# The copy of the transposed attention context out of PSUM, on ScalarE instead of VectorE

## Chip, cores and metric

The kernel runs on all 8 cores of one Trainium2 chip. Each core computes one of the 8 sequences by itself; the cores exchange nothing. The metric is the device time of one execution in microseconds (us), that of the slowest core.

## What is computed

One transformer layer on x of shape (8, 2048, 1024): attention with random features (16 heads of 64, 64 features), residual and layer norm, then an FFN with an expert chosen per sequence, residual and layer norm.

```python
q = split_heads(x @ Wq.T + bq); k = split_heads(x @ Wk.T + bk); v = split_heads(x @ Wv.T + bv)
logits = einsum('bhld,hdf->bhlf', k, W0) - 0.5 * sum(k * k, -1)
alpha  = softmax over all (l, f) of logits
N = einsum('bhlf,bhld->bhfd', alpha, v);  D = sum(alpha, over l)
phi = softmax(einsum('bhld,hdf->bhlf', q, W0), -1)
out = einsum('bhlf,bhfd->bhld', phi, N) / (einsum('bhlf,bhf->bhl', phi, D) + 1e-6)
x2  = layernorm(x + out.reshape(B, L, 1024) @ Wo.T + bo)
# FFN: base linear plus down/relu/up/conv of the one expert with the least loss,
# the loss being computed from the means of x2 and x2*x2 over the sequence
out = layernorm(x2 + x2 @ base_W.T + base_b + y_expert(x2))
```

## The kernel before

All data of a core stay in SBUF as bf16; sums are built in PSUM. Every instruction is put by hand into the queue of one engine in program order, with counting semaphores between the engines ("pe" counts TensorE's, "sc" ScalarE's, "ve" VectorE's). An engine runs its queue in order, so whatever stands behind a waiting instruction waits too. Loads that convert f32 to bf16 are issued from POOL's queue, also in order.

The stages are: K, V and Q products (to about 235 us), the features of K and the sums N and D (`p4_...`, to about 305 us), then the stretch this study is about (305 to 508 us), the choice of the expert, and the FFN with the output.

In the stretch, 16 row tiles of 128 tokens (`lt`) go through a software pipeline of 20 steps `s` (the loop over `range(LT + 4)` near the end of the stretch). In step `s` these are issued, in this order:

- `p5_A(s)`: TensorE multiplies the features with N and D (L646), into three banks in turn; VectorE takes reciprocals of the denominators (L658); ScalarE scales 16 pieces of 128x64 into the context tile in `axD` (L669, L675).
- `p5_B_mm(s-1)`: TensorE transposes the context tile, 8 blocks of 128x128, into bank 3 (L689, L692). The bank is single, so it first waits for the copy that emptied it, and for `p5_A`'s scalings.
- `p5_B_evac(s-1)`: one copy of 128x1024 bf16 from bank 3 to one of two slots in `axD` (L701), before by VectorE. This is the part that the diff moves. It waits for the transposes and for the products that read the slot two tiles ago.
- `p5_C_mm(s-2)`: TensorE multiplies the transposed tile with Wo and adds the bias (L716, L719), 18 products into banks 4 and 5.
- `p5_C_ln(s-3)`: layer norm of a tile: VectorE `bn_stats` and `bn_aggr` (L746, L748, L751), ScalarE Ln and Exp (L754, L757), VectorE the shift `nmr` (L760), ScalarE two normalising writes to `axA` (L765, L769).
- `p5_CW(s-2)`: VectorE adds the residual x from `xtok` to banks 4 and 5 (L730, L733), into `iostg`. Then POOL's queue issues the `xtok` load for four tiles later (L736), which waits for that add.
- `p5_D(s-4)`: TensorE transposes the normalised tile (L780, L783), VectorE copies it to `axC` (L789) and does up to two `bn_stats` for the FFN's means (L799).

In steps 2, 4, 6, 8, 10 and 12 an `emit_me(e)` follows: 16 products of an expert's conv weights with its up weights (L458, L461), each half copied out by ScalarE (L465). They wait for the loads `wct` (2 MB, L438) and `wuaug` (L440) of that expert, and the loads for the next expert wait for these products, since there is one buffer. All experts must be multiplied because the choice isn't known yet.

After step 19 VectorE finishes the means (L799, L844) and TensorE starts the FFN's first products (L875). Copies elsewhere that serve for comparison are L568 (ScalarE, exponentials of a 128x512 tile with a bias per partition) and L964 (ScalarE, a copy of 128x512 with constant bias and scale).

Of the kernel before, what the change touches and what calls it, by code (L numbers as in the profile page):

```python
# [9 lines left out]
AF = mybir.ActivationFunctionType  # L10
# [32 lines left out]
def build_program(dbg=()):  # L43
# [34 lines left out]
    with ExitStack() as ctx:  # L78
# [48 lines left out]
        pbb = [p.bitcast(BF16) for p in pb]  # L127
# [11 lines left out]
        def em(eng, fn):  # L139
            opsq[eng].append(fn)  # L140
# [3 lines left out]
        def wait(eng, key, v):  # L144
            if v and v > 0:
                SCHED.append(("wait", eng, key, v))
                em(eng, lambda e, s=SEM[key], v=v: e.wait_ge(s, v))

        def emi(eng, build, inckey=None, n=1):
            if inckey is None:  # L150
                SCHED.append(("op", eng, None, 0))
                em(eng, build)
                return None
            cnt[inckey] += n
            SCHED.append(("op", eng, inckey, n))
            em(eng, lambda e, b=build, s=SEM[inckey], n=n: b(e).then_inc(s, n))
            return cnt[inckey]
# [149 lines left out]
        for i in range(32):  # L307
            lt, oh = divmod(i, 2)
# [219 lines left out]
        for c in range(C):  # L528
# [10 lines left out]
            for lb in range(4):  # L539
# [6 lines left out]
                for j in range(4):  # L546
                    lt = lb * 4 + j
# [13 lines left out]
                if lb == 0 and c >= 1:  # L561
# [7 lines left out]
                                                   scale=1.0), "sc")  # L569
# [5 lines left out]
            for lb in range(4):  # L575
                wait("tensor", "sc", ek_sc[(c, lb)])
                for j in range(4):
                    lt = lb * 4 + j
# [45 lines left out]
        num_sc, ctxt_ve, x2t_ve, x2_sc, wo_pe, trb_pe = {}, {}, {}, {}, {}, {}  # L624
# [53 lines left out]

        def p5_B_mm(lt):
            if lt - 1 in ctxt_ve:  # L680
                wait("tensor", "ve", ctxt_ve[lt - 1])
            for c in range(C):
                wait("tensor", "sc", num_sc[lt * C + c])
                src = axD[:, AXD_CTX + (lt % 2) * 1024 + c * 128:
                          AXD_CTX + (lt % 2) * 1024 + c * 128 + 128]
                if c == C - 1:
                    trb_pe[lt] = emi("tensor",
                                     lambda t, o=pbb[3][:, c * 128:c * 128 + 128],
                                     a=src: t.transpose(o, a, identb_s[:]), "pe")  # L689
                else:  # L690
                    emi("tensor", lambda t, o=pbb[3][:, c * 128:c * 128 + 128],
                        a=src: t.transpose(o, a, identb_s[:]))  # L692

        def p5_B_evac(lt):
            wait("vector", "pe", trb_pe[lt])
            if lt - 2 in wo_pe:
                wait("vector", "pe", wo_pe[lt - 2])
            ctxt_ve[lt] = emi("vector", lambda v,
                              o=axD[:, AXD_CTXT + (lt % 2) * 1024:
                                    AXD_CTXT + (lt % 2) * 1024 + 1024],  # L700
                              a=pbb[3][:, 0:1024]: v.tensor_copy(o, a), "ve")  # L701

        def p5_C_mm(lt):
            wait("tensor", "ve", ctxt_ve[lt])
            mark = 0
            if lt - 1 in cw_sc:
                wait("tensor", "ve", cw_sc[lt - 1])
            for oh in range(2):
                bank = pb[4 + oh]
                for kc in range(C):  # L710
                    lhs = axD[:, AXD_CTXT + (lt % 2) * 1024 + kc * 128:
                              AXD_CTXT + (lt % 2) * 1024 + kc * 128 + 128]
                    rhs = wg[:, 8192 + kc * 1024 + oh * 512:
                             8192 + kc * 1024 + oh * 512 + 512]
                    emi("tensor", lambda t, o=bank[:, 0:512], a=lhs, b=rhs,
                        st=(kc == 0): t.matmul(o, a, b, start=st, stop=False))  # L716
                mark = emi("tensor", lambda t, o=bank[:, 0:512], a=onesrow_s[:],
                           b=rows3b[0:1, 1024 + oh * 512:1024 + oh * 512 + 512]:
                           t.matmul(o, a, b, start=False, stop=True), "pe")  # L719
            wo_pe[lt] = mark  # L720
# [82 lines left out]
        for s in range(LT + 4):  # L803
            if s < LT:
                p5_A(s)
            if 1 <= s <= LT:
                p5_B_mm(s - 1)
                p5_B_evac(s - 1)
            if 2 <= s <= LT + 1:
                p5_C_mm(s - 2)  # L810
            if 3 <= s <= LT + 2:
                p5_C_ln(s - 3)
            if 2 <= s <= LT + 1:
                p5_CW(s - 2)
            if 4 <= s <= LT + 3:
                p5_D(s - 4)
            if s in (2, 4, 6, 8, 10, 12, 14, 16):
                emit_me_next()
# [104 lines left out]
        for e in range(E):  # L923
            emi("scalar", lambda sc, e=e: sc.activation(
                mid128[:, e * 128:e * 128 + 128], identb_s[:], AF.Identity,
                bias=0.0, scale=maskbc[:, e:e + 1]),
# [12 lines left out]
        for e in range(E):  # L939
            dwe = axD[:, AXD_DW + e * 512:AXD_DW + e * 512 + 512]  # L940
            emi("tensor", lambda t, o=pb[3][:, 0:512],
                a=mid128[:, e * 128:e * 128 + 128], b=dwe,
# [7 lines left out]
        for oh in range(2):  # L950
            bank = pb[4] if oh == 0 else pb[7]
            for e in range(E):
                if oh == 0 and e == E - 1:
# [4 lines left out]
                    a=mid128[0:65, e * 128:e * 128 + 65], b=mall_e,  # L958
# [57 lines left out]
        for lt in range(LT):  # L1016
# [7 lines left out]
            for oh in range(2):  # L1024
                bank = b0 if oh == 0 else b1
                if lt > 0:
                    for kc in range(C):
# [10 lines left out]
                                       a=axB[0:65, AXB_H + lt * 128:  # L1038
                                             AXB_H + lt * 128 + 128],
# [27 lines left out]
            if lt - 2 in o_sd:  # L1067
                wait("scalar", "so0" if lt % 2 == 0 else "so1", o_sd[lt - 2])
            emi("scalar", lambda sc, o=iostg[:, (lt % 2) * 1024:(lt % 2) * 1024 + 512],
                a=b0[:, 0:512], b=nmr, r=rstd:  # L1070
                sc.activation(o, a, AF.Identity, bias=b, scale=r))
            o_sc[lt] = emi("scalar", lambda sc,
                           o=iostg[:, (lt % 2) * 1024 + 512:(lt % 2) * 1024 + 1024],
                           a=b1[:, 0:512], b=nmr, r=rstd:
# [141 lines left out]
```

How the kernel before makes its waits and increments, by code:

```python
        def wait(eng, key, v):  # L144
            if v and v > 0:
                SCHED.append(("wait", eng, key, v))
                em(eng, lambda e, s=SEM[key], v=v: e.wait_ge(s, v))
# [1 line left out]
        def emi(eng, build, inckey=None, n=1):  # L149
            if inckey is None:
                SCHED.append(("op", eng, None, 0))
                em(eng, build)
                return None
            cnt[inckey] += n
            SCHED.append(("op", eng, inckey, n))
            em(eng, lambda e, b=build, s=SEM[inckey], n=n: b(e).then_inc(s, n))
            return cnt[inckey]
```

## Time and profile before

| | |
|---|---|
| median of 2 runs | 624.72 us (623.38 to 626.05) |
| profiled execution | 628.55 us |
| its span on the slowest core (core 5) | 627.0 us |
| spans of the 8 cores | 611.1 to 627.0 us (core 4: 613.5) |
| busy, share of the span | TensorE 77%, VectorE 40%, ScalarE 37%, POOL 4% |
| mean granted TensorE clock, core 5 | 0.885 of full |

The profiled execution is one more run of the same program; its own time and its span differ by what lies around the first and last instruction. All rows below are of the slowest core unless they say otherwise. A granted clock of 1.00 is 2.4 GHz for TensorE, 0.50 is 1.2 GHz. ScalarE's and VectorE's instructions overlap with their neighbours, so that the time from one start to the next is what one takes of the queue, and is shorter than the duration listed.

### The profile page before, as it was taken

How to read it: one execution, taken by the hardware profiler on the slowest of the kernel's cores; microseconds unless marked ns; L12 is line 12 of the kernel's file. 1: busy time of each engine (PE TensorE's matmuls, PEld its weight loads, DVE VectorE, ACT ScalarE, POOL GpSimd, SP SyncE). 2: the span in 40 equal slices, each digit the busy share in tenths (PEclk: the TensorE clock that was granted, in tenths of full speed). 3: DMA queues.
4: the chain of work that ended last, by engine and by line, in shares of the span. 5: the costliest groups of instructions: out<-in, count | busy, mean ns of one | idle time of the engine just before them, and what ended most of it. 6: DMA issues, size and time to landing. Idle time of an engine off the chain costs nothing.

```text
span 627.0 us, 8634 instructions; the slowest of 8 cores (611.1 to 627.0 us)
## 1 busy us (share of the span) xinstructions
PE 482.5 (77%) x2799; PEld 238.4 (38%) x2799; DVE 253.5 (40%) x638; ACT 233.0 (37%) x736; POOL 26.7 (4%) x54
## 2 busy tenths in 40 slices
PE   0689999998788767876678468597697468898984
PEld 0234444444444436756324234243343233233331
DVE  3000024445666563223205053353557760355553
ACT  0124310004665663343527064363455311333333
POOL 2020000000000000000201011011000000000000
PEclk9989999999999997585878598686889876999998
DMA  7659542007000007062599485675818000022222
GB/s 99 112 101 157 97 80 53 1 1 135 1 2 1 2 2 134 11 109 45 77 158 160 93 154 91 128 132 80 160 28 201 1 1 1 33 101 101 101 101 100
DMA packets 10428, 49.26 MB, mean 79 GB/s; under 512 B 1917, under 2 KB 3072, under 8 KB 7889
## 3 DMA queue, kind: packets, MB, share of 16 engines
q0 software_dynamic: 6864, 38.12, 35.5%
q1 hardware_dynamic: 3522, 10.60, 4.5%
q8 instruction: 24, 0.39, 0.3%
q14 instruction: 18, 0.15, 0.1%
HBM read 77.38 MB, written 9.45 MB: 138 GB/s over the span
## 4 chain that ended last, share of the span: by engine, by line
PE 48%; DMA 22%; DVE 12%; ACT 11%; issue 6%; POOL 1%; DVEq 0%; ACTq 0%; POOLq 0%
DMA scr<-wuaug 16%; PE pb L322 8%; PE pb L461 7%; PE pb L281 6%; PE pb L1033 5%; PE pb L356 4%; DMA axA<-xT 4%; ACT scr L392 2%; ACT scr L397 2%; PE pb L583 2%; PE pb L553 2%; DMA wg<-wk 2%; PE pb L415 1%; PE pb L1002 1%; DVE scr L535 1%
## 5 line engine op out<-in xcount | busy, mean ns | idle before, releaser
L392 ACT ACTIVATE scr<-pb,mxb 128x64 bf16<-128x64 f32 x128 | 42.2, 329 | 94.7 <-DVE mxb L387 94.7
L281 PE MATMUL pb<-axA,wg 128*128 128x512 bf16 x224 | 57.1, 397 | 24.8 <-DMA axA<-xT 23.8
L461 PE MATMUL pb<-wg,scr 128*65 128x512 bf16 x112 | 41.9, 536 | 39.8 <-DMA scr<-wuaug 32.9
L716 PE MATMUL pb<-wg,axD 128*128 128x512 bf16 x256 | 62.3, 387 | 5.7 <-DVE iostg L733 5.1
L1033 PE MATMUL pb<-wg,axC 128*128 128x512 bf16 x240 | 56.7, 378 | 7.3 <-ACT iostg L1075 7.3
L356 PE MATMUL pb<-axA,wg 128*128 128x512 bf16 x224 | 53.6, 379 | 1.0 <-DVE axC L329 1.0
L322 PE MATMUL pb<-wg,axA 128*128 128x512 bf16 x224 | 53.6, 379 | 0.0
L669 ACT ACTIVATE axD<-pb,ddbuf 128x64 bf16<-128x64 f32 x128 | 46.7, 384 | 15.8 <-DVE ddbuf L658 15.3
L675 ACT ACTIVATE axD<-pb,ddbuf 128x64 bf16<-128x64 f32 x128 | 47.3, 390 | 0.0
L286 ACT ACTIVATE axD<-pb,smallsb 128x512 bf16<-128x512 f32 x32 | 22.0, 687 | 60.8 <-PE pb L278 60.8
L281 PEld LDWEIGHTS pb<-axA,wg 128*128 128x128 bf16 x224 | 22.6, 102 | 54.0 <-issue 30.2
L397 ACT ACTIVATE scr<-pb,mxb 128x64 bf16<-128x64 f32 x128 | 42.7, 334 | 0.0
L465 ACT CAST scr<-pb 65x512 bf16<-65x512 f32 x16 | 9.3, 582 | 78.8 <-PE pb L458 69.0
L461 PEld LDWEIGHTS pb<-wg,scr 128*65 128x65 bf16 x112 | 14.9, 146 | 62.1 <-issue 58.9
L360 DVE TENSOR_SCALAR scr<-pb,smallsb 128x512 bf16<-128x512 f32 x32 | 24.0, 751 | 30.5 <-PE pb L353 30.5
L716 PEld LDWEIGHTS pb<-wg,axD 128*128 128x128 bf16 x256 | 23.1, 99 | 34.5 <-issue 12.6
L329 DVE TENSOR_TENSOR axC<-pb,bvbc 128x512 bf16<-128x512 f32 x32 | 22.1, 691 | 32.6 <-PE pb L319 32.6
L1033 PEld LDWEIGHTS pb<-wg,axC 128*128 128x128 bf16 x240 | 22.4, 97 | 33.7 <-issue 10.0
L568 ACT ACTIVATE scr<-pb,shftcol 128x512 bf16<-128x512 f32 x32 | 21.9, 687 | 34.6 <-PE pb L556 34.6
L553 PE MATMUL pb<-w0pb,axD 128*128 128x128 bf16 x128 | 24.7, 274 | 12.3 <-DVE scr L535 10.0
L322 PEld LDWEIGHTS pb<-wg,axA 128*128 128x128 bf16 x224 | 21.8, 98 | 26.6 <-issue 0.4
L658 DVE RECIPROCAL ddbuf<-pb 128x6 f32<-128x6 f32 (+1 forms) x48 | 6.8, 173 | 58.3 <-PE pb L646 58.1
(170 smaller groups left out, 740.6 us busy)
## 6 DMA issues: line engine op xcount, KB each, us to landing
wg<-wct POOLq DMA_DIRECT2D x8, 2048.0 KB, 16.0
out<-iostg SPq DMA_DIRECT2D x16, 512.0 KB, 2.6
axA<-xT POOLq DMA_DIRECT2D x4, 1024.0 KB, 13.3
wg<-wk POOLq DMA_DIRECT2D x2, 1024.0 KB, 10.3
wg<-wv POOLq DMA_DIRECT2D x1, 2048.0 KB, 28.3
wg<-wq POOLq DMA_DIRECT2D x1, 2048.0 KB, 14.5
wg<-wo POOLq DMA_DIRECT2D x1, 2048.0 KB, 15.9
xstg<-xtok POOLq DMA_DIRECT2D x8, 256.0 KB, 10.9
```

What stands on the lines that cost most here:

```text
L281: st=(kc == 0): t.matmul(o, a, b, start=st, stop=False))
L322: st=(kc == 0): t.matmul(o, a, b, start=st, stop=False))
L356: st=(kc == 0): t.matmul(o, a, b, start=st, stop=False))
L360: v.tensor_scalar(o, a, b, None, ALU.add), "ve")
L392: sc.activation(o, i_, AF.Exp, bias=b, scale=1.0))
L397: sc.activation(o, i_, AF.Exp, bias=b, scale=1.0), "sc")
L461: st=(kc == 0): t.matmul(o, a, b, start=st, stop=False))
L553: t.matmul(o, a, b, start=True, stop=False))
L669: sc.activation(o, i_, AF.Identity, bias=0.0, scale=r))
L675: sc.activation(o, i_, AF.Identity, bias=0.0, scale=r), "sc")
L716: st=(kc == 0): t.matmul(o, a, b, start=st, stop=False))
L1033: st=(kc == 0): t.matmul(o, a, b, start=st, stop=False))
```

## The change

The copy `p5_B_evac` goes from VectorE's queue to ScalarE's, as an activation of kind Identity with constant bias and scale. The two waits on it in TensorE's queue change from VectorE's semaphore to ScalarE's. The waits of the copy itself are the same, now in ScalarE's queue.

```diff
         def p5_B_mm(lt):
             if lt - 1 in ctxt_ve:
-                wait("tensor", "ve", ctxt_ve[lt - 1])
+                wait("tensor", "sc", ctxt_ve[lt - 1])
             for c in range(C):
                 wait("tensor", "sc", num_sc[lt * C + c])
...
         def p5_B_evac(lt):
-            wait("vector", "pe", trb_pe[lt])
+            wait("scalar", "pe", trb_pe[lt])
             if lt - 2 in wo_pe:
-                wait("vector", "pe", wo_pe[lt - 2])
-            ctxt_ve[lt] = emi("vector", lambda v,
+                wait("scalar", "pe", wo_pe[lt - 2])
+            ctxt_ve[lt] = emi("scalar", lambda sc,
                               o=axD[:, AXD_CTXT + (lt % 2) * 1024:
                                     AXD_CTXT + (lt % 2) * 1024 + 1024],
-                              a=pbb[3][:, 0:1024]: v.tensor_copy(o, a), "ve")
+                              a=pbb[3][:, 0:1024]:
+                              sc.activation(o, a, AF.Identity, bias=0.0,
+                                            scale=1.0), "sc")
 
         def p5_C_mm(lt):
-            wait("tensor", "ve", ctxt_ve[lt])
+            wait("tensor", "sc", ctxt_ve[lt])
```

## Rows read from the trace of the kernel before

**Rows 1.** The chain that ended last, in time: start us, us, what.
```profile
384.55 16.93 DMA scr<-wuaug
...
401.71 3.17 PE pb L461 x7
...
410.83 15.36 DMA scr<-wuaug
```

**Rows 2.** Timeline, TensorE, slowest core: start us, us, engine, line, operation [idle before].
```profile
324.32 1.88 PE L461 MATMUL pb<-wg,scr 128*65 128x512 bf16 x7 [3.38 <-DMA scr<-wuaug]
...
351.83 1.46 PE L461 MATMUL pb<-wg,scr 128*65 128x512 bf16 x3 [8.36 <-DMA scr<-wuaug]
```

**Rows 3.** Timeline, TensorE, core 4.
```profile
316.52 1.67 PE L461 MATMUL pb<-wg,scr 128*65 128x512 bf16 x7 [0.39 <-DMA scr<-wuaug]
```

**Rows 4.** Timeline, ScalarE, the last steps.
```profile
467.56 0.31 ACT L669 ACTIVATE axD<-pb,ddbuf 128x64 bf16<-128x64 f32 x1 [2.24 <-DVE ddbuf L658]
...
470.52 0.42 ACT L675 ACTIVATE axD<-pb,ddbuf 128x64 bf16<-128x64 f32 x1
470.72 0.41 ACT L754 ACTIVATE lnst<-lnst,epscol 128x1 f32<-128x1 f32 x1
...
471.78 0.81 ACT L765 ACTIVATE axA<-iostg,lnst 128x512 bf16<-128x512 f32 x1 [0.36 <-DVE lnst L760]
472.50 0.80 ACT L769 ACTIVATE axA<-iostg,lnst 128x512 bf16<-128x512 f32 x1
...
480.03 0.80 ACT L769 ACTIVATE axA<-iostg,lnst 128x512 bf16<-128x512 f32 x1
484.77 0.29 ACT L754 ACTIVATE lnst<-lnst,epscol 128x1 f32<-128x1 f32 x1 [3.94 <-DVE lnst L751]
```

**Rows 5.** Timeline, VectorE, the last steps.
```profile
463.54 0.16 DVE L760 SCALAR_TENSOR_TENSOR lnst<-lnst 128x1 f32<-128x1 f32 x1 [1.38 <-ACT lnst L757]
464.23 0.69 DVE L730 TENSOR_TENSOR iostg<-pb,scr 128x512 f32<-128x512 f32 x1 [0.53 <-PE pb L719]
...
467.23 0.31 DVE L658 RECIPROCAL ddbuf<-pb 128x6 f32<-128x6 f32 x3
467.45 0.66 DVE L701 COPY axD<-pb 128x1024 bf16<-128x1024 bf16 x1
...
471.52 0.16 DVE L760 SCALAR_TENSOR_TENSOR lnst<-lnst 128x1 f32<-128x1 f32 x1 [1.91 <-ACT lnst L757]
471.77 0.69 DVE L730 TENSOR_TENSOR iostg<-pb,xstg 128x512 f32<-128x512 f32 x1
...
474.76 0.30 DVE L658 RECIPROCAL ddbuf<-pb 128x6 f32<-128x6 f32 x3
...
482.49 0.68 DVE L701 COPY axD<-pb 128x1024 bf16<-128x1024 bf16 x1
483.08 0.69 DVE L746 BATCH_NORM_STATS2 lnst<-iostg 128x6 f32<-128x512 f32 x1
...
491.74 0.69 DVE L730 TENSOR_TENSOR iostg<-pb,scr 128x512 f32<-128x512 f32 x1 [0.51 <-PE pb L719]
```

**Rows 6.** Timeline, TensorE, the last steps.
```profile
471.48 0.97 PE L692 MATMUL pb<-identb_s,axD 128*128 128x128 bf16 x7
...
473.20 1.89 PE L716 MATMUL pb<-wg,axD 128*128 128x512 bf16 x8 [0.63 <-DVE iostg L733]
```

**Rows 7.** Groups by line: shapes, count, busy us, mean ns, idle before.
```profile
L701 DVE COPY axD<-pb 128x1024 bf16<-128x1024 bf16 x16 | 10.8, 676 | 3.0 <-PE pb L689 3.0
...
L568 ACT ACTIVATE scr<-pb,shftcol 128x512 bf16<-128x512 f32 x32 | 21.9, 687 | 34.6 <-PE pb L556 34.6
...
L964 ACT ACTIVATE axB<-pb 128x512 bf16<-128x512 f32 x1 | 0.6, 598 | 3.9 <-PE pb L944 3.9
```

**Rows 8.** Busy time by engine in one stretch of the last steps.
```profile
core 5: us, PE busy (x) PEld busy (x) DVE busy (x) ACT busy (x) POOL busy (x), PEclk, DMA share, GB/s
...
473.60:481.20 7.60, 5.58 (x36) 2.56 (x35) 5.49 (x14) 5.29 (x20) 0.00 (x0) 1.00 0.95 237
```

**Rows 9.** Timeline, POOL's issues of the loads.
```profile
384.03 0.53 POOL L438 DMA_DIRECT2D wg<-wct  x1 [10.08 <-PE pb L646]
...
398.40 0.53 POOL L736 DMA_DIRECT2D scr<-xtok  x1 [7.21 <-DVE iostg L733]
...
425.11 0.53 POOL L736 DMA_DIRECT2D xstg<-xtok  x1 [7.01 <-DVE iostg L733]
```

## The prediction

> **What bounds the kernel now.** The copy in question sits in the merged stretch that computes the attention output, the first layer norm and the FFN's weight products together, from about 305 to 508 us of a span of 627.0. I read first the chain of waits in order of time. In it, up to 459 us, the pieces alternate: a `wct`/`wuaug` load of 15 to 17 us, then TensorE's 16 products of `emit_me` on what has landed, then the next load [rows 1]. So in this part the end is set by DMA and by the products at the half clock (seven of them take 3.17 us), not by VectorE or ScalarE. TensorE's own rows say how much room the rest has: on the slowest core TensorE stood idle for 3.38 us before the first load of this stretch had landed [rows 2]; there are six such waits on that core, up to 8.36 us long, and this is the shortest. Core 4, whose span is 13.5 us shorter, has only 0.39 us at its first [rows 3].
>
> After 459 us there is no more load to wait for and the last steps (my count: 13 to 19, one row tile of 128 tokens entering each) run as fast as the engines hand work to each other. Here the rows of ScalarE and VectorE must be laid side by side [rows 4, 5]. In step 14 the reciprocals end and ScalarE starts its 16 scalings at 467.56; they follow each other at some 0.197 us (467.56 to 470.72 is 3.16 us for 16), although each is listed with up to 0.42 us, because they overlap. Ln starts at 470.72, right behind them, Exp follows, VectorE's `nmr` comes at 471.52, the residual adds at 471.77, then the copy to `axC` and two `bn_stats`, and at 474.76 the next reciprocals. The loop from the reciprocals at 467.23 to those at 474.76 is 7.53 us. It is ScalarE's queue that releases `nmr`; VectorE stood idle 1.91 us for it. The old copy (467.45, L701) and the two `bn_stats` behind it lie wholly beside ScalarE's scalings. TensorE isn't the bound in this loop: its products L716 waited 0.63 us for VectorE's add at 473.20 [rows 6], and longer in the next step.
>
> **The change, part by part.**
>
> *Removed from VectorE:* 16 copies of 128x1024 bf16 out of PSUM at 0.676 us, 10.8 us in all [rows 7]. In the steps where VectorE then waits for ScalarE anyway this gives nothing. It gives something in the one step where the copy is still there and the scalings are not, step 16: L701 at 482.49, `bn_stats` at 483.08, and Ln at 484.77 is one that waited for VectorE (3.94 us, released by L751) [rows 4, 5]. Gain 0.59 us, the start of one to the start of the next.
>
> *Added to ScalarE:* 16 copies of the same shape with constant bias and scale. The trace has none of 1024 columns. The nearest row is L964, 128x512 with constant bias, 598 ns [rows 7]. The slope comes from two forms with one per-partition operand: 128x512 in 687 ns [rows 7] and an isolated 128x64 in 0.31 us [rows 4], so (687 - 310) / 448 = 0.84 ns a column. 598 + 512 x 0.84 = 1.03 us. What it takes of the queue is less, since neighbours overlap by 0.09 us (L765 lasts 0.81 and L769 starts 0.72 later [rows 4]): 0.94, and I take 0.95. Bounds: 0.5 if ScalarE read this tile two elements at a time (0.60 less the overlap), 1.5 if it cost two halves of the slow kind (2 x 0.80, from L765 and L769, less the overlap).
>
> The Trainium skill, Perfetto Trace Analysis, section Optimizing Scalar/DVE Operations, speaks against this move: an operation that either engine can do is faster on VectorE where that has a performance mode, and handing it to ScalarE may pay where VectorE is saturated. Here VectorE was busy 5.49 of 7.60 us [rows 8], which is not saturated, and the trace agrees on the price so far as it shows it (0.676 us on VectorE against 0.598 on ScalarE for half the columns).
>
> *Where the 0.95 us lie.* On ScalarE `p5_B_evac(s-1)` stands behind the 16 scalings of `p5_A(s)` and ahead of Ln, Exp and the two normalising writes of `p5_C_ln(s-3)`. Queued behind it are thus Ln, Exp, so VectorE's `nmr`, and by VectorE's order the residual adds, the `axC` copy, the `bn_stats` and the next step's reciprocals, for which ScalarE itself waits. It also delays `xtok` loads on POOL's queue, which wait for the adds. Step by step, on the slowest core:
> - Step 13: `nmr` at 463.54 had slack; the adds started only at 464.23, released by TensorE (0.53 us idle) [rows 5]. New: 463.54 + 0.95 + 0.25 (the step from `nmr` to adds, 471.52 to 471.77) = 464.74, so +0.51.
> - Step 14: whole loop through ScalarE: +0.95. Step 15: the same, +0.95.
> - Step 16: no scalings left. The copy on ScalarE starts when the normalising writes of step 15 are done (480.03 + 0.80 + 2.41 = 483.2) and is over by 484.2; Ln comes at 484.77 + 2.41 - 0.59 = 486.6, so it is covered by 2.4 us. VectorE's saving: -0.59.
> - Steps 17 to 19 have no such copy; they move as a whole.
> Sum 0.51 + 0.95 + 0.95 - 0.59 = 1.82, so +1.8. With the bounds of the copy: 0.5 gives 0.06 + 0.5 + 0.5 - 0.59 = +0.5, and 1.5 gives 1.06 + 1.5 + 1.5 - 0.59 = +3.5.
>
> *TensorE's new waits.* `p5_B_mm(s)` now waits for a copy that follows `p5_A(s)`'s scalings, for which it waited already. In step 15 it started at 471.48; new: 470.72 + 0.22 + 0.51 + 0.95, about 472.4, its 8 transposes end near 473.6, and the products behind it wait for the add until 473.20 + 1.46 = 474.7 [rows 6]. Covered by 1.1 us; without that cover it would cost up to 0.95 a step. In the part bound by DMA each pair of steps starts with idle engines, so the same arithmetic shifts TensorE's last work ahead of the wait by about 0.5 us, against 3.38 and more of idle time: nothing on the slowest core, at most 0.3 on core 4, which has 13.5 us to spare. The second `xtok` load of a pair starts 1.46 us later on POOL; it is used four steps on: nothing.
>
> So the profiled execution would go from 628.55 (span 627.0, 1.55 around it) to 630.4. The median of the runs shown is 624.72, 3.8 below that execution; the same +1.8 on it gives 626.5 us. A measurement of this kernel can tell about 2%, 12.5 us, from no change.
>
> **Rivals.**
>
> *Faster: the load chain gets shorter.* The second `xtok` load of a pair is issued 13.85 us after the `wuaug` load in one period (398.40 against 384.55, which then took 16.93) and 14.28 in a later one (425.11 against 410.83, 15.36) [rows 1, 9]. If `xtok` traffic holds back the tail of `wct`, a start 1.46 us later moves some of it behind the landing. Five periods have such a pair. If half of the shift were returned, 5 x 0.73 = 3.7 us: 624.7 + 1.8 - 3.7 = 622.8. It decides from 0.4 us a period. For it: late issue goes with short loads. Against: one queue serves both in order, and the later periods may be shorter for another reason.
>
> *Slower by the clock.* With the loop at 8.5 instead of 7.5 us TensorE is less busy; if its clock fell from 2.4 to 1.2 GHz in the tail, where it now reads 1.00 throughout with TensorE busy 5.58 of 7.60 us [rows 8], the 18 products of a step would take 18 x 3.17 / 7 = 8.2 us (a product of 512 columns at the half clock, from the seven that take 3.17 [rows 1]) instead of 18 x 1.89 / 8 = 4.3 [rows 6]. Step 17, where VectorE waits for them (491.74 [rows 5]), would pay 3.9, and steps 15 and 16 about 1 each: 626.5 + 6 = 632.5. Against: TensorE already has its pauses in this window, 2 of 7.60 us, without a fall.
>
> *Faster through the issue of the loads.* If VectorE's copy, which stands within a microsecond or so of each issue of `wct`, holds back what POOL does for that load, then each of the six loads after the change lands up to 0.68 us earlier, 4 us in sum: 624.7 + 1.8 - 4 = 622.5. Against it is that POOL's issues last 0.53 us each, whatever runs on VectorE beside them [rows 9]. The Trainium skill, SBUF — State Buffer, section Who interferes with whom, has such a rule: a VectorE operation in a two-port mode keeps GpSimd, and with it the writing of DMA descriptors, waiting.
>
> **How the numbers follow.** Forecast 0.60; the shorter load chain 0.22; the clock 0.08; the port 0.03; 0.07 for what I don't see (among it a cost of this copy beyond my bounds). Three executions of the unchanged kernel lie between 623.38 and 628.55, so 3 us on either side are noise. The range reaches from 620.0 (the faster cases less noise) to 632.5 (the dear copy, or the clock). Faster by over 2% 0.02, within 0.94, slower 0.04: no case but the unseen reaches 12.5 us.
>
> **What would show it.** Right: a copy on ScalarE near 1.03 us; VectorE's `nmr` idle time up by some 0.9 us in steps 14 and 15; the stretch from the last `emit_me` product to the 16 products of L875 longer by about 2 us; and from the adds of step 13 (464.23) to those of step 17 (491.74) [rows 5], 27.5 us now, longer by 1.3; TensorE's waits for loads no shorter than before by more than 1 us. Wrong: a copy under 0.7 us, loads landing a microsecond sooner in each period, a TensorE clock below 1.00 in steps 13 to 16, or TensorE waiting for ScalarE's copy ahead of its transposes with nothing behind it to cover.

## The result and the profile after

The changed kernel took 630.37 us (median of 11 runs) against 623.89 for the kernel before (median of 10): ratio 1.0105, 95% interval 1.0073 to 1.0136, so about 6.5 us longer, 4.6 to 8.5. Run once more in the second batch below it gave 1.0087, 1.0055 to 1.0119. That is inside the range predicted and within 2%, but clear of zero and three and a half times the +1.8 us forecast. All ratios here compare undisturbed executions only: in some executions, whatever the kernel, the cores of one die show a lower clock and the time is some per cent longer. The profiled execution took 630.35 us, span 628.8 on core 4, the slowest.

I cut every core's execution at two places: the end of the last product of `emit_me`, and the start of the first product of the FFN (L875 before, L877 after; the change moves the lines behind it by two, and the kernels of the experiments move them further). The part between is the "tail". On core 4 after the change the cuts are in these rows of TensorE's timeline:

```profile
455.30 0.63 PE L458 MATMUL pb<-wg,scr 128*65 128x512 bf16 x1
...
472.06 1.89 PE L718 MATMUL pb<-wg,axD 128*128 128x512 bf16 x8 [0.86 <-DVE iostg L735]
...
478.50 1.04 PE L692 MATMUL pb<-identb_s,axD 128*128 128x128 bf16 x7 [1.54 <-ACT lnst L756]
...
480.86 3.51 PE L718 MATMUL pb<-wg,axD 128*128 128x512 bf16 x8 [1.20 <-DVE iostg L735]
...
503.85 1.44 PE L877 MATMUL pb<-wg,axC 128*128 128x512 bf16 x3 [2.33 <-DVE mstat L801]
```

455.30 + 0.63 = 455.93, and 503.85 - 455.93 = 47.92 us. The same two cuts on all cores, in the one profiled execution of each kernel:

| | tail, mean of 8 cores (each core) | from the FFN's first product to the end | up to the last `emit_me` product, mean |
|---|---|---|---|
| before | 44.0 (43.6 to 45.1) | five cores 119.5 to 119.7, three 124.1 to 124.5 | 452.8 |
| after | 48.0 (47.0 to 49.1) | four cores 120.0 to 120.6, four 124.5 to 124.9 | 450.2 |
| after, run again | 47.9 (46.5 to 49.0) | four cores 120.0 to 121.0, four 124.4 to 124.8 | 451.3 |

So 4.0 us come from the tail and, on the quicker kind of core, 0.8 from behind it (0.4 on the slower kind), against an interval that begins at 4.6. The part bound by loads, where 12 of the 16 copies stand, shows no loss; its mean lies between 448.9 and 452.8 us for the kernels of this study, without order, but for one (454.7), of which more below.

ScalarE's timeline of core 4, the rows that answer to [rows 4]:

```profile
468.47 0.42 ACT L675 ACTIVATE axD<-pb,ddbuf 128x64 bf16<-128x64 f32 x1
468.66 1.14 ACT L702 ACTIVATE axD<-pb 128x1024 bf16<-128x1024 bf16 x1
469.57 0.42 ACT L756 ACTIVATE lnst<-lnst,epscol 128x1 f32<-128x1 f32 x1
...
480.51 1.00 ACT L702 ACTIVATE axD<-pb 128x1024 bf16<-128x1024 bf16 x1
484.29 0.29 ACT L756 ACTIVATE lnst<-lnst,epscol 128x1 f32<-128x1 f32 x1 [2.78 <-DVE lnst L753]
```

The copy (L702) starts at 468.66, right behind the scalings, and Ln at 469.57: it takes 0.91 us of the queue, listed with 1.14 because it overlaps its neighbours; the one with idle time behind it (480.51) lasts 1.00. VectorE's timeline, answering to [rows 5]:

```profile
461.93 0.16 DVE L762 SCALAR_TENSOR_TENSOR lnst<-lnst 128x1 f32<-128x1 f32 x1 [3.27 <-ACT lnst L759]
462.17 0.69 DVE L732 TENSOR_TENSOR iostg<-pb,scr 128x512 f32<-128x512 f32 x1
...
465.17 0.31 DVE L658 RECIPROCAL ddbuf<-pb 128x6 f32<-128x6 f32 x3
465.39 0.66 DVE L748 BATCH_NORM_STATS2 lnst<-iostg 128x6 f32<-128x512 f32 x1
...
470.38 0.16 DVE L762 SCALAR_TENSOR_TENSOR lnst<-lnst 128x1 f32<-128x1 f32 x1 [3.42 <-ACT lnst L759]
470.62 0.69 DVE L732 TENSOR_TENSOR iostg<-pb,xstg 128x512 f32<-128x512 f32 x1
...
473.62 0.31 DVE L658 RECIPROCAL ddbuf<-pb 128x6 f32<-128x6 f32 x3
...
478.83 0.16 DVE L762 SCALAR_TENSOR_TENSOR lnst<-lnst 128x1 f32<-128x1 f32 x1 [3.42 <-ACT lnst L759]
479.42 0.69 DVE L732 TENSOR_TENSOR iostg<-pb,xstg 128x512 f32<-128x512 f32 x1 [0.43 <-issue]
...
487.08 0.69 DVE L732 TENSOR_TENSOR iostg<-pb,scr 128x512 f32<-128x512 f32 x1 [1.94 <-PE pb L721]
```

`nmr` now waits 3.42 us for ScalarE where it waited 1.91, and comes every 8.45 us (461.93, 470.38, 478.83) where the loop took 7.53. Of the 1.51 us of added waiting 0.92 are the longer loop; the other 0.59 are the time that VectorE no longer spends on the copy. No copy stands behind the reciprocals any more (465.39 is `bn_stats`), and nothing is gained by it. Two rows are new. At 479.42 the adds start 0.43 us idle "issue", that is VectorE waited for nothing that the profile shows. At 487.08 they wait 1.94 us for TensorE (L721). The reason stands in TensorE's rows above: the 8 products at 480.86 took 3.51 us, those at 472.06 took 1.89. TensorE paused for 1.54 and 1.20 us just before. The stretches of that core:

```profile
core 4: us, PE busy (x) PEld busy (x) DVE busy (x) ACT busy (x) POOL busy (x), PEclk, DMA share, GB/s
...
472.50:477.00 4.50, 4.46 (x25) 1.81 (x23) 2.81 (x9) 3.05 (x16) 0.00 (x0) 1.00 0.96 228
477.00:481.00 4.00, 1.30 (x9) 0.90 (x10) 1.74 (x4) 3.55 (x8) 0.00 (x0) 0.97 0.98 253
481.00:485.00 4.00, 4.00 (x11) 1.21 (x10) 3.01 (x7) 1.01 (x3) 0.00 (x0) 0.60 0.37 94
485.00:489.00 4.00, 2.87 (x20) 1.30 (x18) 2.06 (x5) 1.52 (x2) 0.00 (x0) 1.00 0.00 0
```

The granted clock was 1.00, fell, was 0.60 on average from 481 to 485 and came back. On the slowest core of the kernel before (core 5) the 8 products of the same step (16) ran at 1.00:

```profile
480.74 1.89 PE L716 MATMUL pb<-wg,axD 128*128 128x512 bf16 x8 [1.90 <-DVE iostg L733]
```

### The profile page after: what moved, and what is told of

Read it like the earlier page. It is cut to its first block, busy times and chain, and to the rows that moved or that the text cites. A ratio compares the mean times of both kernels' runs of the same rounds, so it can differ in the third digit from the quotient of the medians.

```text
span 628.8 us, 8634 instructions; the slowest of 8 cores (611.7 to 628.8 us)
## 1 busy us (share of the span) xinstructions
PE 477.3 (76%) x2799; PEld 233.5 (37%) x2799; DVE 243.3 (39%) x622; ACT 247.7 (39%) x752; POOL 26.8 (4%) x54
## 4 chain that ended last, share of the span: by engine, by line
PE 47%; DMA 23%; DVE 11%; ACT 10%; issue 6%; POOL 1%; DVEq 0%; ACTq 0%; POOLq 0%
DMA scr<-wuaug 13%; PE pb L322 8%; PE pb L281 6%; PE pb L461 5%; PE pb L1035 5%; DMA xstg<-xtok 4%; PE pb L356 4%; DMA axA<-xT 4%; ACT scr L392 2%; ACT scr L397 2%; PE pb L718 2%; PE pb L583 2%; PE pb L553 2%; DMA wg<-wk 1%; PE pb L415 1%
## 5 line engine op out<-in xcount | busy, mean ns | idle before, releaser
L718 PE MATMUL pb<-wg,axD 128*128 128x512 bf16 x256 | 64.5, 397 | 9.2 <-DVE iostg L735 6.4
L461 PE MATMUL pb<-wg,scr 128*65 128x512 bf16 x112 | 38.7, 503 | 40.5 <-DMA scr<-wuaug 33.6
L553 PE MATMUL pb<-w0pb,axD 128*128 128x128 bf16 x128 | 23.3, 264 | 12.8 <-DVE scr L535 10.0
```

Of the source, the lines that this page charges most:

```text
L553: t.matmul(o, a, b, start=True, stop=False))
```

## The experiments

Each kernel's tail was cut as above, in one profiled execution of it. Unless a line says otherwise the ratio is to the kernel before, over the same runs.

**First batch: where the loss is, and what makes it.**

The copy behind Exp instead of ahead of Ln, still on ScalarE:

```diff
+        def p5_C_ln(lt, hook=None):
...
             sc_r = emi("scalar", ... AF.Exp ...)
+            if hook is not None:
+                p5_B_evac(hook)
             wait("vector", "sc", sc_r)
...
-                p5_B_evac(s - 1)
+                if s < 3:
+                    p5_B_evac(s - 1)
...
-                p5_C_ln(s - 3)
+                p5_C_ln(s - 3, s - 1 if s <= LT else None)
```

> The copy stays on ScalarE but is queued behind Ln and Exp of the layer norm (ahead of the two normalising writes), so nmr on VectorE no longer waits for it. I call tail the time from the end of the last emit_me product to the start of the FFN's first products, mean of 8 cores: 44.0 us before, 48.0 with the change. Theory (the place in ScalarE's queue ahead of Ln costs 1.9 us and TensorE's longer pauses then drop its clock for some 2 more): tail back to 43.5 to 44.0 (VectorE's 0.6 us in step 16 are kept), no product group of 8 longer than 2 us in it, ratio to before 0.996 to 1.003. Rival (a copy on ScalarE costs by itself, through its length or TensorE's wait for it, wherever it stands): tail 46 to 48, ratio near 1.008.

Ratio 1.001 (0.9969 to 1.0051); tail 44.3 (five cores 43.8 to 44.1; three at 44.5, 44.9 and 45.5, each with a group of products at the lower clock). ScalarE and TensorE on core 0:

```profile
461.98 0.41 ACT L756 ACTIVATE lnst<-lnst,epscol 128x1 f32<-128x1 f32 x1
462.48 0.20 ACT L759 ACTIVATE lnst<-lnst 128x1 f32<-128x1 f32 x1
462.62 1.02 ACT L702 ACTIVATE axD<-pb 128x1024 bf16<-128x1024 bf16 x1
463.54 0.80 ACT L769 ACTIVATE axA<-iostg,lnst 128x512 bf16<-128x512 f32 x1
...
469.50 0.41 ACT L756 ACTIVATE lnst<-lnst,epscol 128x1 f32<-128x1 f32 x1
```

```profile
463.90 1.06 PE L692 MATMUL pb<-identb_s,axD 128*128 128x128 bf16 x7 [1.18 <-ACT axD L702]
...
465.10 1.89 PE L718 MATMUL pb<-wg,axD 128*128 128x512 bf16 x8
```

Ln comes every 7.52 us again. The copy is as long as in the changed kernel and still on ScalarE, and TensorE waits longer for it (1.18 us ahead of its transposes), but `nmr` doesn't. So neither the copy's length nor TensorE's wait made the loss; the place ahead of Ln did. The tail was still 0.3 us above the upper end of my 43.5 to 44.0. On core 0 `nmr` of step 16 does come 0.6 us sooner behind the adds of step 15 (5.56 us for 6.17 before). But those adds came 0.35 late behind an "issue" pause like the one above, and the adds of step 16 then waited 0.54 us for TensorE, which no undisturbed core did before.

The copies of tiles 0 to 11 on ScalarE and the others on VectorE, and the reverse:

```diff
+            on_sc = lt < 12        # the reverse: lt >= 12
+            q = "scalar" if on_sc else "vector"
-            wait("scalar", "pe", trb_pe[lt])
+            wait(q, "pe", trb_pe[lt])
...
```

> Copies of tiles 0 to 11 on ScalarE, 12 to 15 on VectorE as before. Theory (the part bound by loads hides it all): tail 44.0 us, time as before, ratio 0.997 to 1.003. Rival that the loads' chain gained 2 us (131.4 against 133.5 us from the first to the last emit_me of the steps, medians of 8 cores): ratio 0.995 to 0.998. Rival that the rest of the lost time was in the load-bound part: ratio 1.004 or more.

> Copies of tiles 12 to 15 on ScalarE, 0 to 11 on VectorE as before. Theory: the whole loss is here, tail 47.5 to 48.5 us, ratio 1.006 to 1.011. Rival (the loss came from the load-bound steps): tail under 46, ratio under 1.004.

Twelve copies in the load-bound steps: ratio 0.9989 (0.9949 to 1.0028), tail 44.2. The four of the tail: ratio 1.0038 (0.998 to 1.0097), which tells nothing by itself, and tail 47.1, which does: 47.1 to 47.7 on seven cores and 45.5 on core 7, the one core on which no group of products was slow. (This profile is of an execution of 638.77 us, whose cores 2 and 3 reached the tail only at 465 us, some 10 us later than any other; their tails are like the rest.) So a quarter of the copies makes three quarters and more of the loss, and three quarters of them, moved alone, none that can be measured. On core 7 the stretch from the last `emit_me` product to the adds of step 17 is 489.05 - 454.30 = 34.75 us, against 491.74 - 458.87 = 32.87 [rows 5] before:

```profile
453.92 0.38 PE L458 MATMUL pb<-wg,scr 128*65 128x512 bf16 x1
```

```profile
489.05 0.69 DVE L740 TENSOR_TENSOR iostg<-pb,scr 128x512 f32<-128x512 f32 x1 [0.51 <-PE pb L729]
```

That is 1.9 us for the four copies, with no fall of the clock. The load chain's gain of my second case isn't shown either way: an interval of 2.5 us on either side can hold it.

The change with 16 products that nobody reads, where TensorE pauses:

```diff
+        def fill(n):
+            for k in range(n):
+                emi("tensor", lambda t, k=k: t.matmul(
+                    pb[7][:, 0:512], wg[:, 8192 + k * 128:8192 + k * 128 + 128],
+                    wg[:, 8192 + k * 512:8192 + k * 512 + 512], start=True, stop=True))
...
+            if s == 15:
+                wait("tensor", "sc", me_sc[E - 1])
+            if 15 <= s <= 16:
+                fill(3 if s == 15 else 6)     # ahead of p5_B_mm(s - 1)
...
+            if 15 <= s <= 16:
+                fill(3 if s == 15 else 4)     # behind it
```

The wait only makes sure that ScalarE has read bank 7 before it is overwritten.

> The change as it is, plus 16 products of 128x512 whose result nobody reads (into the free bank 7), put where TensorE pauses in steps 15 and 16 (3 and 3, 6 and 4). They add work and take none away. Theory (about half of the tail's growth is TensorE's clock, which fell after those pauses): all product groups of 8 in the tail at 1.9 us, tail 45.8 to 46.5 against 48.0. Rival (the clock isn't set by these pauses, or was not what cost): tail 48 or longer by the products' own 0.2 us each.

Tail 46.3 on every core (46.1 to 46.5), 1.7 us less than without the added work. TensorE on core 0, where the group answering to the one at 480.86 above:

```profile
461.43 1.46 PE L808 MATMUL pb<-wg 128*128 128x512 bf16 x6
463.12 1.00 PE L692 MATMUL pb<-identb_s,axD 128*128 128x128 bf16 x7 [0.23 <-ACT lnst L756]
...
464.09 1.02 PE L808 MATMUL pb<-wg 128*128 128x512 bf16 x4
465.47 1.89 PE L718 MATMUL pb<-wg,axD 128*128 128x512 bf16 x8 [0.36 <-DVE iostg L735]
```

It takes 1.89 us. The ratio was 1.0008 (0.9968 to 1.0047). The tail has 2.3 us more than before, but behind it all eight cores took 120.3 to 120.9 us in this execution and none was of the slower kind: 120.6 in the mean for 121.4 before. Together 1.5 us, a ratio of 1.002, which fits. Whether the products had a part in that or the mix fell so by chance isn't shown. The tail is the surer measure: its eight values lie within 0.4 us.

**Second batch: controls, the dose, and the clock behind the tail.**

The kernel before with the same 16 products:

> The kernel before with the same 16 unread products at the same places of steps 15 and 16. Theory (there the clock hardly falls, so they have little to give): tail 43.6 to 44.6 us on all cores, also on the two or three that had 44.7 to 45.1 by a fall of the clock. Rival (such products shorten the tail by themselves, by another way than the clock): tail 42.5 or less, as much shorter than 44.0 as they made the changed kernel's.

One execution: tail 43.85 (43.6 to 44.2), 0.2 below the 44.0 without them and no core above 44.2; the six cores of the kernel before without a slow group had 43.8 in the mean. As expected; such products don't shorten the tail except by the clock. With them in both kernels the change costs 46.3 - 43.85 = 2.5 us of tail, so that of the 4.0 us without them 1.5 are the clock's.

The copy done twice:

```diff
+            if lt - 1 in ctxt_ve:
+                wait("scalar", "sc", ctxt_ve[lt - 1])
+            emi("scalar", lambda sc,
+                              o=scr[:, SCR_EK + (lt % 2) * 1024:
+                                    SCR_EK + (lt % 2) * 1024 + 1024],
+                              a=pbb[3][:, 0:1024]:
+                              sc.activation(o, a, AF.Identity, bias=0.0, scale=1.0))
             ctxt_ve[lt] = emi("scalar", ...)
```

> The change with each copy done twice on ScalarE (the first into a free place, unread). Theory (in steps 13, 14 and 15 every 0.9 us on ScalarE ahead of Ln lies on the path, in step 16 it is covered): tail longer by 3 x 0.9 = 2.7 us at a full clock, so 50.5 to 52.5 from 48.0 with the clock as it falls. Rival (what costs is the hand-over to another engine or TensorE's wait for it, not the time on ScalarE): tail 48 to 49.

One execution, tail 49.75: three cores 48.8 to 49.0, five 50.2 to 50.7. ScalarE on core 0:

```profile
459.36 1.14 ACT L704 ACTIVATE scr<-pb 128x1024 bf16<-128x1024 bf16 x1
460.26 1.15 ACT L710 ACTIVATE axD<-pb 128x1024 bf16<-128x1024 bf16 x1
...
468.71 1.14 ACT L704 ACTIVATE scr<-pb 128x1024 bf16<-128x1024 bf16 x1
```

The loop is now 468.71 - 459.36 = 9.35 us, 0.90 more than with one copy. The mean lies between my 50.5 and the rival's 49, so the tail alone doesn't decide; the loop does, for it grew by the whole second copy. All eight cores had a slow group of products in step 15. On the three at 48.8 to 49.0 the adds of steps 15 and 16 are 6.04 us apart, as with the clock held, so there the slow group lay beside the path: they are 2.5 above the 46.3 of a full clock, near three times 0.90. The five others had a second slow group in step 16 and have 1.4 more. My figure of 50.5 added a whole clock fall to all cores and was too high.

The kernel before with 11 unread products while the expert is chosen:

```diff
-        dbg_rawloss = pe_loss
+        fill(2)                        # behind the loss products
...
+        fill(2)                        # behind pe_mb
         wait("vector", "pe", pe_mb)
...
+        fill(7)                        # behind pe_bc2
```

> The kernel before plus 11 unread products of 128x512 into the free bank 7 where TensorE pauses while the expert is chosen (2, 2 and 7). From the start of the FFN's first products to the end the cores take either 119.6 or 124.5 us (3 of 8 cores before, 4 of 8 with the change), the longer ones with 16 products of the selection in 7.0 instead of 3.6 us. Theory (a clock that fell in that pause): all cores near 119.6 to 120.5, ratio to before 0.992 to 0.999, since the slowest core often is one of the slow kind. Rival (the two kinds have another cause): the same mix of 119.6 and 124.5, ratio 1.000 or above.

Ratio 0.9925 (0.9884 to 0.9966), and all eight cores 117.9 to 118.4 us behind the tail. The slower kind is gone, as expected; the rest is 1.4 below the faster kind of before, more than I expected (119.6 at the least). The two kinds, on the cores 4 and 1 of the changed kernel, then core 0 of this one:

```profile
515.72 3.57 PE L946 MATMUL pb<-axD,scr 128*128 128x512 bf16 x8 [1.94 <-ACT scr L926]
519.08 7.03 PE L962 MATMUL pb<-axB,scr 65*65 65x512 bf16 x16
```

```profile
503.57 3.21 PE L946 MATMUL pb<-axD,scr 128*128 128x512 bf16 x8 [1.94 <-ACT scr L926]
506.62 3.62 PE L962 MATMUL pb<-axB,scr 65*65 65x512 bf16 x16
```

```profile
505.20 1.69 PE L806 MATMUL pb<-wg 128*128 128x512 bf16 x7
507.21 1.89 PE L954 MATMUL pb<-axD,scr 128*128 128x512 bf16 x8 [0.33 <-ACT scr L934]
508.94 3.62 PE L970 MATMUL pb<-axB,scr 65*65 65x512 bf16 x16
```

The same 16 products of the selection take 7.03, 3.62 and 3.62 us. The 8 ahead of them take 3.57, 3.21 and 1.89: also the faster kind began at the lower clock. The granted clock over the 8 and then the 16 products was 0.50 and 0.50, 0.55 and 1.00, 1.00 and 1.00.

The changed kernel once more:

> The changed kernel once more, unedited, beside the others on one chip. Theory: tail 47.5 to 48.5 us, ratio to before 1.004 to 1.011 (4.8 us from the tail and behind it, more or less what the loads do). Rival (part of the 6.5 us was the draw of runs): ratio under 1.006.

Ratio 1.0087 (1.0055 to 1.0119), tail 47.9. The slowdown wasn't a draw of runs, though 5.4 us is as good a figure for it as 6.5.

**Third batch: the change with the clock held, and one copy alone.**

> The change plus both sets of unread products (16 in steps 15 and 16, 11 while the expert is chosen), so that TensorE's clock has no say behind the last load. Theory: tail 46.3 us, and 118.2 to 119.2 from the FFN's first products to the end; against the kernel before with its 11 products alone (44.2 and 118.2, ratio 0.9925) the change costs 2.1 to 3 us: ratio to before 0.994 to 0.999. Rival (the change costs something more elsewhere): ratio 1.000 or above.

Both `fill` edits on the changed kernel: ratio 0.9982 (0.9936 to 1.0029), tail 46.3 (46.1 to 46.4), 118.6 to 119.9 behind it, all inside what I expected but for that last 0.7. Against the kernel before with its 11 products the ratio is 0.6% more, 3.6 us with an uncertainty as large; from the cuts it is 46.3 - 44.2 + 0.8 = 2.9 (behind the tail 119.0 against 118.2 in the mean). So by the cuts the change costs also where TensorE's clock has no say; the ratio can't tell it from nothing.

The kernel before with only tile 15's copy on ScalarE (`on_sc = lt == 15`):

> The kernel before with only the copy of tile 15, that of step 16, on ScalarE. Theory (my term for step 16: VectorE's 0.6 us lie on the path there and ScalarE is free): undisturbed cores have a tail of 43.0 us, against 43.6 before. Rival (TensorE's products take over at once, or the hand-over eats it): 43.5 or more.

One execution: six cores 43.2 to 43.3, one 43.7, one 45.2 with a slow group. Against 43.6 a gain of 0.35 us, not 0.6; the result lies between what I expected and the rival. VectorE on core 3 shows where the rest went:

```profile
477.38 0.16 DVE L770 SCALAR_TENSOR_TENSOR lnst<-lnst 128x1 f32<-128x1 f32 x1 [1.89 <-ACT lnst L767]
...
483.19 0.16 DVE L770 SCALAR_TENSOR_TENSOR lnst<-lnst 128x1 f32<-128x1 f32 x1 [0.79 <-ACT lnst L767]
483.66 0.69 DVE L740 TENSOR_TENSOR iostg<-pb,scr 128x512 f32<-128x512 f32 x1 [0.31 <-PE pb L729]
```

`nmr` comes 5.81 us after the last one, where it took 6.41 before, but then the adds wait 0.31 us for TensorE's products.

> The kernel before with the copy of tile 15 on ScalarE and the 11 unread products while the expert is chosen: the version that the runs so far point to. Theory: tail 43.0 to 43.8 us, 118.2 behind it, ratio to before 0.989 to 0.996. Rival (tile 15 gives nothing): as the 11 products alone, 0.9925, which at this size can only be told by the tail.

Ratio 0.9862 (0.9796 to 0.9927); five cores with a tail of 43.2 to 43.6, three of 44.9 to 45.2; 117.9 to 118.5 behind it. The ratio is below the 0.989 that I expected, and the tail's mean, 44.0, above 43.8, for the three cores had a slow group. It is faster than the kernels before and after the change. That it is faster than the kernel with the 11 products alone isn't shown: the intervals overlap, and tile 15's third of a microsecond can't be told from the ratio.

## Why the prediction was right, and where it was not

The number lies in the range, in part by luck. The forecast itself, +1.8 us, covered less than a third of the 6.5; the range reached far enough because it also carried the dear copy and the fall of the clock, and of these the clock came, which I had given 0.08.

*What bounds the kernel, and that VectorE's relief is worth nothing:* right. The twelve copies in load-bound steps changed nothing that can be measured, and in the tail `nmr` waits for ScalarE.

*The price of the copy on ScalarE:* right, 0.91 us of the queue for the 0.95 taken from L964 and a slope. The Trainium skill, ScalarE: Activation LUTs, section What ACT_TABLE_LOAD costs, gives 186 ns plus 0.833 ns an element for constant operands. By that this copy would take 1.04 us, an estimate; the trace agrees, with 1.00 for the one that had idle time behind it.

*Steps 14 and 15:* right, 0.92 each for 0.95 (8.45 against 7.53).

*Step 13:* 0.51 was too little. The adds came 0.73 later, counted from the last `emit_me` product: 446.81 - 440.72 = 6.09 us on core 0 of the changed kernel with the clock held, 464.23 [rows 5] - 458.87 = 5.36 before. These are its adds and its last product, and then the last product of the kernel before:

```profile
446.81 0.69 DVE L732 TENSOR_TENSOR iostg<-pb,scr 128x512 f32<-128x512 f32 x1
```

```profile
440.14 0.58 PE L458 MATMUL pb<-wg,scr 128*65 128x512 bf16 x1
```

```profile
458.24 0.63 PE L458 MATMUL pb<-wg,scr 128*65 128x512 bf16 x1
```

With the last four copies alone moved it was 5.81, and 0.45 more is near what 0.91 in place of 0.95 gives by my arithmetic. The rest belongs to the twelve early copies: with them on ScalarE its scalings of step 13 start 0.28 us later behind the last `emit_me` product, alone too, where TensorE's products hide it. ScalarE on core 5 with tiles 0 to 11 moved, then before; these are 0.97 and 0.70 us behind that product:

```profile
444.03 0.31 ACT L669 ACTIVATE axD<-pb,ddbuf 128x64 bf16<-128x64 f32 x1 [0.30 <-PE pb L689]
```

```profile
459.57 0.31 ACT L669 ACTIVATE axD<-pb,ddbuf 128x64 bf16<-128x64 f32 x1
```

The kernel with each copy done twice has 0.69 again on five cores, so it isn't the early copies' time. Its cause stays open.

*Step 16:* the saving was 0.35 and not 0.59, because TensorE's products were late next, which I didn't price. And in step 15 the adds lost 0.35 us more to issue. This pause shows in every kernel in which all 16 copies have left VectorE, and in none that has some left there. 0.73 + 0.92 + 0.92 + 0.35 - 0.35 = 2.6 us, near the 2.7 between the 43.6 of undisturbed cores and the 46.3 with the clock held. The forecast of these terms was 1.8, and it fits the 1.9 us of the four copies of the tail moved alone; the other 0.8 come only when all 16 are moved.

*The step that failed: the clock.* I kept it as a case apart, with a chance of 0.08 and 6 us on top, and the forecast held nothing for it. It came on all eight cores in both profiled executions, together with the forecast, and cost 1.7: one group of 8 products, sometimes two, at the lower clock, not three whole steps. I had argued from TensorE's share of idle time before (2 of 7.60 us without a fall). What mattered was that the change makes TensorE's pauses longer in sum. In step 15, 0.63 us before [rows 6] became 0.74 and 0.86; in step 16, 1.90 (the row at 480.74 above) became 1.54 and 1.20 with only the transposes between. Filling these pauses took the slow group away on all 16 cores of the two changed kernels that have the fill, and that is what shows the pauses to be the cause. Their length alone doesn't say which core falls: with the last four copies moved, cores 0 and 7 had the same two pauses (1.52 and 0.84), and only core 0 had the slow group. Nor is a fall new with the change: in the very execution that I predicted from, two cores of the kernel before, 0 and 3, had such a group (tails of 45.1 and 44.7). I had read only the slowest core.

*Not in the prediction at all:* 0.8 us behind the tail, on the quicker cores. Together 2.6 + 1.7 + 0.8 = 5.1 us, less the 0.4 that before's own disturbed cores lost already (44.0 against 43.6), so 4.7, and 4.8 by the cuts: inside the interval of 4.6 to 8.5. The rest up to 6.5, if there is any, stays open; nothing in the load-bound part shows it. Not the slowest core but the mean of the eight grew by 3.8 us (standard error 0.7) over the runs that gave 1.0087, which shows no further cost.

*The signs I named:* the copy near 1.03 us came. `nmr` idles 1.51 us more, not 0.9, since I forgot VectorE's own freed 0.59. From the adds of step 13 to those of step 17 it took 30.9 us on core 4, and 29.3 on core 0 with the clock held, where 27.5 + 1.3 = 28.8 was forecast. And a clock below 1.00 in step 16, which I had named as a sign of being wrong, came too.

*The rivals:* a shorter load chain isn't shown: the part ahead of the tail had 450.2 and 451.3 us against 452.8, but other kernels with the copies on VectorE read 449.9 and 451.1. POOL's issue as the cause of late loads has the same rows against it.

## What to carry to other kernels

Moving an operation to a less busy engine helps only where its old engine ends last; ask instead what is queued behind its new place. Here the same copy on the same engine cost some 2.5 us ahead of Ln even with the clock held (4.0 without), and nothing that the ratio shows two instructions later, behind Exp, where the queue has a hole while it waits for another engine. And when a change makes the matrix engine's pauses longer, price a fall of its clock together with the stall, not as an alternative to it, and look for the fall on all cores.

## What the runs showed of the hardware that I had not expected

- Unread products in TensorE's pauses paid for themselves: 16 took 1.7 us off the changed kernel's tail and 11 took the whole kernel to 0.9925 of before, while they cost nothing where the clock stood (43.85 against the 43.8 of undisturbed cores).
- With copies gone from VectorE's queue and added to ScalarE's, short waits "issue" or longer hand-overs turn up at other places, far from the edit. At the FFN's first layer norm VectorE waits for ScalarE's Exp; core 5 before, core 4 after:

```profile
542.33 0.16 DVE L1064 SCALAR_TENSOR_TENSOR lnst<-lnst 128x1 f32<-128x1 f32 x1 [0.79 <-ACT lnst L1061]
```

```profile
544.13 0.16 DVE L1066 SCALAR_TENSOR_TENSOR lnst<-lnst 128x1 f32<-128x1 f32 x1 [1.14 <-ACT lnst L1063]
```

0.79 against 1.14 us for the same pair of instructions, neither of them touched. It is 1.14 on every core of every kernel in which all 16 copies have left VectorE's queue, wherever they stand in ScalarE's, and 0.79 on every core of all the others; the "issue" pause in step 15 keeps to the same kernels. The part behind the tail has 119.5 to 119.7 us on the quick cores before, 120.0 to 120.6 after, and 119.3 to 119.5 with only the last four copies moved. So it goes with what VectorE's queue holds ahead of it, and not with ScalarE's work. No run tells why; I take it for the supply of instructions to the engines, which is argued and not shown.
